# Layer normalisations applied by ScalarE instead of VectorE in a graph, LSTM and attention kernel

### Which function is being tuned?

```python
def _layernorm(x, axis=-1, eps=1e-05):
    m = jnp.mean(x, axis=axis, keepdims=True)
    v = jnp.var(x, axis=axis, keepdims=True)
    return (x - m) / jnp.sqrt(v + eps)

# _L0_gnn_ref: two graph layers, then LSTMs over windows of 1, 2, 3 and 4 times
    h = jax.nn.relu(jnp.einsum('ts,bsh->bth', adj, x @ Wg0 + bg0))
    h = jax.nn.relu(jnp.einsum('ts,bsh->bth', adj, h @ Wg1 + bg1))
    for p in range(1, MAX_SKIP + 1):
        ...
        last = _lstm_last(Wih[p - 1], Whh[p - 1], bih[p - 1], bhh[p - 1], wins)
        h = h.at[:, idx, :].set(last.reshape(Bv, nw, Hd))
# _L1_gnn_ref: masked attention with 4 heads of 32
    scores = jnp.einsum('bhid,bhjd->bhij', q, k) / np.sqrt(HEAD_DIM) + mask
    attn = jax.nn.softmax(scores, axis=-1)
    out = jnp.einsum('bhij,bhjd->bhid', attn, v)

    x = _layernorm(x + _L0_gnn_ref(x, adj, ...), axis=-1)
    x = _layernorm(x + _L1_gnn_ref(x, L1_gnn_W, adj), axis=-1)
```

### What does the change do?

The instruction that applies a normalisation moves from VectorE (subtract the mean, multiply by rstd) to ScalarE (an Identity activation with scale rstd and bias minus the mean times rstd, one per row). GpSimd keeps minus the mean in place of the mean, and computes the bias in one more instruction at the end of its chain, behind a semaphore of its own. The pieces keep their places in the static order. VectorE keeps the statistics.

```diff
--- before.py
+++ after.py
@@ -233,7 +233,7 @@
         return [(n, piece[1]) for n in ("turned_mm", "y_done")]
     if kind in ("stat1", "stat2"):
         n = kind[-1]
-        names = ("stats_done", "pair_done", "half_done", "square_done", "eps_done", "rstd_done")
+        names = ("stats_done", "pair_done", "half_done", "square_done", "eps_done", "rstd_done", "offset_done")
         return [(name + n, piece[1]) for name in names]
     if kind == "norm1":
         return [("x1_done", piece[1])]
@@ -381,7 +381,8 @@
         mean_sum, mean_gap, squares, squares_eps, half_gap, gap_square, var_eps = (
             sb(n, [P, QB], F32)
             for n in ("mean_sum", "mean_gap", "squares", "squares_eps", "half_gap", "gap_square", "var_eps"))
-        mean = sb("mean", [P, 2, GB], F32)
+        minus_mean = sb("minus_mean", [P, 2, GB], F32)
+        offset = sb("offset", [P, 2, GB], F32)
         rstd = sb("rstd", [P, 2, GB], F32)
         x1t_hi = sb("x1t_hi", [P, 2, W], F16)
         x1t_lo = sb("x1t_lo", [P, 2, W], F16)
@@ -571,7 +572,7 @@
         def _(pool):
             owned(pool, ["prob_lo_done", "z_done"])
             owned(pool, [name + n for n in "12" for name in ("pair_done", "half_done", "square_done", "eps_done",
-                                                             "rstd_done")])
+                                                             "rstd_done", "offset_done")])
             pool.memset(ident[:], 0.0).then_inc(consts_done, 1)
             pool.memset(ones_col[:], 1.0).then_inc(consts_done, 1)
             pool.memset(minus_half[:], -0.5).then_inc(consts_done, 1)
@@ -603,7 +604,7 @@
                     pool.tensor_tensor(mean_gap[:], even[:, :, 1], odd[:, :, 1], ALU.subtract)
                     pool.tensor_tensor(squares[:], even[:, :, 2], odd[:, :, 2], ALU.add).then_inc(S["pair_done" + n], 1)
                     pool.wait_ge(S["pair_done" + n], after("pair_done" + n, q, g))
-                    pool.tensor_tensor(mean[:, i, cut], mean_sum[:], half[:], ALU.mult)
+                    pool.tensor_tensor(minus_mean[:, i, cut], mean_sum[:], minus_half[:], ALU.mult)
                     pool.tensor_scalar(squares_eps[:], squares[:], 1.0 / D, EPS, ALU.mult, ALU.add)
                     pool.tensor_tensor(half_gap[:], mean_gap[:], half[:], ALU.mult).then_inc(S["half_done" + n], 1)
                     pool.wait_ge(S["half_done" + n], after("half_done" + n, q, g))
@@ -616,6 +617,9 @@
                     pool.wait_ge(S["eps_done" + n], after("eps_done" + n, q, g))
                     pool.tensor_tensor(rstd[:, i, cut], var_eps[:], minus_half[:],
                                        ALU.pow).then_inc(S["rstd_done" + n], 1)
+                    pool.wait_ge(S["rstd_done" + n], after("rstd_done" + n, q, g))
+                    pool.tensor_tensor(offset[:, i, cut], minus_mean[:, i, cut], rstd[:, i, cut],
+                                       ALU.mult).then_inc(S["offset_done" + n], 1)
                 return go
 
             def prob_low(g, q, b):
@@ -870,7 +874,7 @@
 
         @block.scalar
         def _(act):
-            owned(act, ["gate_act", "tanh_done", "hi_done", "expo_done"])
+            owned(act, ["gate_act", "tanh_done", "hi_done", "expo_done", "x1_done", "out_done"])
             def weights(g, n):
 
                 act.wait_ge(weights_mm, n + 1)
@@ -912,6 +916,24 @@
                 act.wait_ge(S[done], after(done, (c, s), g))
                 act.activation(tanh_c[:, c, 0:n], cell[:, c, 0:n], ACT.Tanh, scale=0.5).then_inc(S["tanh_done"], 1)
 
+            def normalise(n):
+                def go(g, q):
+                    i = int(n) - 1
+                    src, dst, at, done = (y, x1, q, "x1_done") if n == "1" else (z, result, q % 2, "out_done")
+                    act.wait_ge(S["offset_done" + n], after("offset_done" + n, q, g))
+                    if n == "2":
+
+                        act.wait_ge(out_stored[q % 2], (g * (NQ // 2) + q // 2 + 1) * 16)
+                    elif not (isinstance(g, int) and g == 0):
+
+                        act.wait_ge(S["z_done"], before("z_done", order_of("z_done", g)[0], g))
+                    for b in range(QB):
+                        r = q * QB + b
+                        ins = act.activation(dst[:, at * QB + b, :], src[:, at * QB + b, :], ACT.Identity,
+                                             bias=offset[:, i, r:r + 1], scale=rstd[:, i, r:r + 1])
+                    ins.then_inc(S[done], 1)
+                return go
+
             def high(kind):
                 def go(g, q):
                     dst = x1t_hi[:, q % 2, :] if kind == "turn" else part[kind, "hi"][:, q, :]
@@ -936,14 +958,14 @@
 
             run(act, {"weights": weights, "graph": graph, "cell_mm": gates, "cell_tanh": cell_tanh,
                       "turn": high("turn"), "query": high("query"), "key": high("key"), "value": value_high,
-                      "expo": expo})
+                      "expo": expo, "norm1": normalise("1"), "out": normalise("2")})
 
 
         @block.vector
         def _(dve):
             owned(dve, ["graph_evac0", "graph_evac1", "input_done", "forget_done", "cell_done",
                         "hidden_done", "hidden_hi", "hidden_lo", "y_done", "stats_done1", "stats_done2",
-                        "x1_done", "out_done", "mix_evac", "max_done", "shift_hi", "shift_lo",
+                        "mix_evac", "max_done", "shift_hi", "shift_lo",
                         "recip_done"])
             dve.wait_ge(small_in, 16 * SMALL)
             dve.tensor_tensor(b_sum[:], b_raw[:, 0, :], b_raw[:, 1, :], ALU.add).then_inc(prep_dve, 1)
@@ -1046,24 +1068,6 @@
                     ins.then_inc(S["stats_done" + n], 1)
                 return go
 
-            def normalise(n):
-                def go(g, q):
-                    i = int(n) - 1
-                    src, dst, at, done = (y, x1, q, "x1_done") if n == "1" else (z, result, q % 2, "out_done")
-                    dve.wait_ge(S["rstd_done" + n], after("rstd_done" + n, q, g))
-                    if n == "2":
-
-                        dve.wait_ge(out_stored[q % 2], (g * (NQ // 2) + q // 2 + 1) * 16)
-                    elif not (isinstance(g, int) and g == 0):
-
-                        dve.wait_ge(S["z_done"], before("z_done", order_of("z_done", g)[0], g))
-                    for b in range(QB):
-                        r = q * QB + b
-                        ins = dve.tensor_scalar(dst[:, at * QB + b, :], src[:, at * QB + b, :], mean[:, i, r:r + 1],
-                                                rstd[:, i, r:r + 1], ALU.subtract, ALU.mult)
-                    ins.then_inc(S[done], 1)
-                return go
-
             def low(kind):
                 def go(g, q):
                     hi, lo = ((x1t_hi[:, q % 2, :], x1t_lo[:, q % 2, :]) if kind == "turn"
@@ -1114,10 +1118,10 @@
                                   ALU.mult).then_inc(S["mix_evac"], 1)
 
             run(dve, {"weights": weights, "graph": graph, "cell_mm": new_cell, "cell_end": cell_end,
-                      "cell_out": cell_out, "stat1": moments_of("1"), "norm1": normalise("1"),
+                      "cell_out": cell_out, "stat1": moments_of("1"),
                       "turn": low("turn"), "query": low("query"), "key": low("key"), "value": value_low,
                       "score": row_maxima, "parts": parts, "shift": shift, "mix": mix,
-                      "stat2": moments_of("2"), "out": normalise("2")})
+                      "stat2": moments_of("2")})
 
 
 INPUTS = ["x", "adj", "L0_gnn_Wg0", "L0_gnn_bg0", "L0_gnn_Wg1", "L0_gnn_bg1", "L0_gnn_Wih", "L0_gnn_Whh",
```

### Where does the old version spend its time?

The page is one execution under the profiler, slowest core; times in us unless marked ns, Lnnn a source line. Parts: engine busy times, 40 slices in busy tenths (PEclk is TensorE's granted clock), DMA queues, the critical chain, the costliest instruction groups (busy, mean ns, idle before and its releaser), DMA issues.

```text
span 1118.5 us, 21091 instructions
## 1 busy us (share of the span) xinstructions
PE 937.3 (84%) x7770; PEld 628.4 (56%) x7770; DVE 884.2 (79%) x1973; ACT 640.5 (57%) x1194; POOL 387.4 (35%) x789
## 2 busy tenths in 40 slices
PE   5999899878998799978998799978998869875653
PEld 3657556665576556665576555755566635554332
DVE  3476887888978988789878878789888899888545
ACT  3777676547665476555765376654765556542311
POOL 3000400465016620366015640266104660266146
PEclk9999999999999899998999889998999889986775
DMA  7100133002320133001330023101320013100311
GB/s 183 39 10 11 39 76 77 11 20 71 74 56 21 38 88 73 14 19 57 78 75 11 20 78 77 47 21 37 78 57 12 11 53 90 30 21 20 78 37 39
DMA packets 88424, 54.47 MB, mean 49 GB/s; under 512 B 9954, under 2 KB 88324, under 8 KB 88324
## 3 DMA queue, kind: packets, MB, share of 16 engines
q1 hardware_dynamic: 86212, 52.09, 18.6%
q10 hardware_dynamic: 2112, 1.05, 0.3%
HBM read 19.28 MB, written 8.39 MB: 25 GB/s over the span
## 4 chain that ended last, share of the span: by engine, by line
PE 48%; DVE 23%; POOL 10%; SPq 9%; issue 5%; ACT 3%; DMA 1%; POOLq 0%; DVEq 0%; ACTq 0%
SPq L548 8%; PE ps_gate L743 6%; PE ps_gate L745 6%; PE ps_gate L744 5%; PE ps_gate L748 3%; PE ps_gate L750 3%; PE ps_gate L749 3%; PE ps_graph L710 3%; POOL rstd L617 2%; DVE result L1062 2%; POOL prob_lo L624 2%; DVE hidden L1016 2%; PE ps_graph L713 2%; PE ps_graph L715 2%; DVE stats L1045 2%
## 5 line engine op out<-in xcount | busy, mean ns | idle before, releaser
L905 ACT ACTIVATE gate<-ps_gate,bias_half 128x512 f32<-128x512 f32 (+2 forms) x448 | 251.4, 561 | 121.0 <-PE ps_gate L750 99.4
L624 POOL TENSOR_TENSOR prob_lo<-prob_t 128x512 f16<-128x512 f32 x128 | 137.0, 1076 | 445.5 <-ACT prob_t L931 445.4
L743 PE MATMUL ps_gate<-state_hi,w_hi 128*128 128x256 f16 (+2 forms) x528 | 166.2, 315 | 7.0 <-DVE run_lo L1026 5.8
L745 PE MATMUL ps_gate<-state_lo,w_hi 128*128 128x256 f16 (+2 forms) x528 | 166.0, 314 | 0.0
L744 PE MATMUL ps_gate<-state_hi,w_lo 128*128 128x256 f16 (+2 forms) x528 | 165.7, 314 | 0.0
L1016 DVE SCALAR_TENSOR_TENSOR hidden<-gate,tanh_c 128x256 f32<-128x256 f32 (+2 forms) x176 | 103.6, 589 | 44.8 <-ACT tanh_c L913 43.8
L913 ACT ACTIVATE tanh_c<-cell 128x256 f32<-128x256 f32 (+2 forms) x176 | 90.0, 512 | 80.3 <-DVE cell L1008 55.6
L748 PE MATMUL ps_gate<-run_hi,w_hi 128*128 128x256 f16 (+2 forms) x384 | 119.6, 311 | 0.0
L749 PE MATMUL ps_gate<-run_hi,w_lo 128*128 128x256 f16 (+2 forms) x384 | 119.3, 311 | 0.0
L905 ACT ACTIVATE gate<-ps_gate,bias 128x256 f32<-128x256 f32 (+2 forms) x176 | 100.2, 569 | 32.8 <-PE ps_gate L750 28.9
L750 PE MATMUL ps_gate<-run_lo,w_hi 128*128 128x256 f16 (+2 forms) x384 | 119.0, 310 | 0.0
(11 more groups left out here) (196 smaller groups left out, 2390.4 us busy)
## 6 DMA issues: line engine op xcount, KB each, us to landing
y<-in_x SPq DMA_DIRECT2D x32, 256.0 KB, 3.1
query_stack<-query_hi SPq DMA_DIRECT2D x128, 64.0 KB, 2.0
key_stack<-key_hi SPq DMA_DIRECT2D x128, 64.0 KB, 2.0
out<-result SPq DMA_DIRECT2D x32, 256.0 KB, 2.2
x_in<-in_x SPq DMA_DIRECT2D x28, 256.0 KB, 3.1
query_stack<-query_lo SPq DMA_DIRECT2D x64, 64.0 KB, 2.0
key_stack<-key_lo SPq DMA_DIRECT2D x64, 64.0 KB, 2.0
x_in<-in_x ACTq DMA_DIRECT2D x4, 256.0 KB, 4.4
```

Source lines behind the costliest of these rows:

```text
L624: pool.tensor_tensor(prob_lo[:, b, :, :], prob_t[:, b, :, :], prob_hi[:, b, :, :], ALU.subtract).then_inc(S["prob_lo_done"], 1)
L743: pe.matmul(o, w_hi[:, w, :], columns(src_hi, c, s), start=True, stop=False)
L745: mm = pe.matmul(o, w_hi[:, w, :], columns(src_lo, c, s), start=False, stop=t == 0)
L905: act.activation(gate[:, c, i, 0:n], gate_bank(g, c, s, i), ACT.Tanh, bias=bc[:, w:w + 1], scale=scale).then_inc(S["gate_act"], 1)
```

### What were the times without the change?

| what | value |
|---|---|
| median of 3 runs | 1119.02 us (1118.3 to 1123.24) |
| the profiled execution's own time | 1120.93 us |
| its span | 1118.5 us |
| mean granted TensorE clock | 0.927 |
| TensorE matmuls busy | 937.3 us (84%) |
| VectorE busy | 884.2 us (79%) |
| ScalarE busy | 640.5 us (57%) |
| GpSimd busy | 387.4 us (35%) |
| chain that ended last, by engine | TensorE 48%, VectorE 23%, GpSimd 10%, SyncE's queue 9%, ScalarE 3% |

### What did the forecast say?

No single engine was taken to bound the steady groups; TensorE's idle time was largely VectorE being late. Relief 14 us, plus 3 in the tail, minus 3 for GpSimd's chain, made 14 us: 1105 us, range 1086 to 1127.

### Did it help?

The kernel now needs 3.2% more time.

The change made the kernel slower. It took 1154.79 us (median of 4 runs, 1152.68 to 1158.68) against 1118.66 us for the kernel before, measured again beside it; the ratio is 1.0317 with a 95% interval of 1.0293 to 1.0341. The profiled execution has a span of 1150.9 us, against 1118.5 us before, at the same mean granted clock of 0.927.

What follows compares the result with a forecast made beforehand.

Steps and rivals of the forecast that it cites:

- The work that moves: 256 scale-and-shift instructions leave VectorE, 88.1 us; ScalarE receives them at about 0.31 us each, 79 us in all.
- ScalarE idles 50 us per group: Room on ScalarE for the moved activations, estimated at 10 us per group against 50 us idle.
- The way to the other side: In-order ScalarE, held by GpSimd before normalisations, delays gates and exponentials: 1119 + 32 + 8 - 14 - 10, about 1135 us; slower 0.23.
- The 0.5 us: ScalarE's wait for GpSimd at a normalisation, about 0.5 us at most of the 64 places.
- the 10 us that the same sum took off again: The last term, - 10, in the sum for the slower outcome, 1119 + 32 + 8 - 14 - 10, about 1135 us.
- The 14 us from VectorE's relief: Steady stretch: VectorE, relieved of a tenth of its work, gives back about a quarter of TensorE's 58 us of waits.
- its three waits for it: TensorE's steady-stretch waits for VectorE: row maxima 30.5 us, low half of the state 14.7 us, x 12.8 us.
- The offset and the tail: Last 40 us: about 3 us gained on result; longer GpSimd chain to x: 8 groups at about 0.4 us, 3 us lost.

### Why was the prediction wrong?

The prediction was 1105 us, with 0.62 for faster; the kernel took 1154.79 us, 3.2% slower than before. The main cause is where the second normalisation stands in ScalarE's fixed order. It stands directly behind a chain of small GpSimd instructions that ends in the offset, and in front of the tanh of the LSTM recurrence and of the exponentials. ScalarE idles 92.7 us there over the run (VectorE at its own place for it: 22.9 us), and then spends 1.65 us per quad on the activations before it gets to what stands behind them. With the same instructions and only three of the four places per group moved later in ScalarE's order, the kernel took 1108.78 us, 0.9909 of the time before. Those three had been held 0.35, 2.59 and 2.00 us in a steady group. The fourth, the last piece of a group, had been held 5.58 us, was not moved, and was still held 4.04 us. So the place of a hold counted for more than its length.

Point by point:

- **The work that moves.** By the prediction VectorE was to lose 88 us, and lost 96.3 us. ScalarE's part was estimated at 79 us, 0.31 us for each activation, from a line through two tanh sizes. It gained 91.9 us: one lasts 0.48 us, and four in a row take 1.65 us, as one starts 0.39 us after another. The estimate was a quarter too low for a row of four, which isn't what decided the outcome. The Trainium skill, "ScalarE: Activation LUTs", section "Rules for kernel authors", gives about 0.3 us for an activation with a bias operand and about 0.83 ns for each element; an estimate from that page for 128 elements is 0.41 us, near the 0.39 us from start to start here.
- **"ScalarE idles 50 us per group" as room for it.** This is the step that failed. The prediction took the room from ScalarE's average idle time, and its sum held nothing for the added work or for a wait on ScalarE. For the work alone that is nearly right: with the same activations put into the kernel before on constant data, waiting for no other engine, the time rose by 0.42%. For the wait alone it is right too: with ScalarE only waiting for rstd at these places, the time was 0.9974 of before, although rstd ended 67 us of ScalarE's waits. With both, the work behind the wait, it was 1.023, where the two add up to 1.0016. The wait uses up the idle time in which the work was to be done, and the work then delays what stands behind it. In the changed kernel one tanh started 3.9 us after its input was ready, and VectorE waited 3.73 us for it.
- **The way to the other side.** As its rival the prediction named the mechanism, that ScalarE in its order is held by GpSimd's chain, with 1135 us, and gave slower a chance of 0.23. It added up a wait and a separate price for the work, where the runs show that neither costs much without the other. It priced the wait at 0.5 us for each of 64 places. Measured were 38 waits of 102.3 us in all, 2.7 us each, 30 of them at the second normalisation. The 0.5 us had no row behind it, and neither had the 10 us that the same sum took off again. The trace of the kernel before showed how long VectorE waited at its own place, 2.0 us each time. In the fixed order ScalarE has less to do between the statistics and this place than VectorE, most clearly in the fourth quad, where VectorE has further LSTM pieces and is not held in any of the six steady groups, while ScalarE is held 5.58 us. In a steady group GpSimd's chain took 3.3 us from its first instruction to the end of rstd.
- **The 14 us from VectorE's relief.** With less work on VectorE, TensorE was to get back a quarter of its three waits for it; no row gave the quarter. TensorE's waits for the row maxima and for the low half of the state were 34.3 and 16.2 us over the whole span, and became 39.2 and 8.4 us. Most of the gain in one was lost in the other, and TensorE's wait for ScalarE's exponentials grew from 11.8 to 39.8 us. With the three places moved later that wait is 14.5 us, and the kernel is 0.91% faster than before, 11 us. That is near the size that was forecast, but the granted clock was higher too, 0.942 to 0.946 in its four runs against 0.928 to 0.935 in those of the kernel before beside them, and TensorE's busy time 928.2 us against 937.3 us. How much of the 11 us is VectorE's relief and how much the clock was not separated.
- **The offset and the tail.** The last 40 us were to gain 3 us, as four instructions of result would take 1.3 us on ScalarE in place of 3.75 us on VectorE (the difference is 2.45 us). They took 1.65 us, but ScalarE waits up to 7.59 us for the offset there, and from the first x of the last group to the end the kernel takes 91.1 us instead of 88.6 us. TensorE's wait for x hardly changed (18.1 us before and 16.3 us after, in the larger of its two groups of such waits), which speaks for a small cost of the longer GpSimd chain on the way to x, priced at 3 us. That cost by itself was not measured.

Both normalisations share the loss unevenly. With the first alone on ScalarE the kernel took 1125.23 us (1.0049), with the second alone 1143.56 us (1.0216). The first is computed at a group's start, where ScalarE waits only 9.6 us in all for it. The two halves add up to 1.0265 of the 1.0317. What the rest is made of stays open, as does the separate price of the 0.25 us product that makes the offset; all 64 products are in the kernel with the three places moved, at 0.9909. With the wait and the work put into the kernel before, where VectorE still applies both normalisations and there is no product, the time was 1.023 of before.

On order, the Trainium skill, "Perfetto Trace Analysis", section "Tensor Engine Instruction (MATMUL, LD_WEIGHTS)", says that ScalarE, VectorE and GpSimd are strict first in, first out. This case agrees: the tanh whose input was ready at 494.15 us started at 498.04 us, behind a result that was held for 2.59 us.

### What carries over to other kernels?

Before work moves to an engine with idle time, look at the place in that engine's order that it will get, and ask when the engine arrives there and when the input does. A wait and a piece of work that are each free can be dear in series, as 0.9974 and 1.0042 became 1.023 here. When an operation changes engines, its place in the new engine's order has to be chosen anew: three places moved a few pieces later turned 1.0317 into 0.9909. The longest hold is not always the first to move: here the one of 5.58 us, with no tanh of its group's LSTM behind it, could stay.

### What did the runs show of the hardware that was not expected?

The instruction that applies the second normalisation has a steady length on ScalarE and not on VectorE. The lengths of one instruction (min, median, max in ns), before and after:

```profile
L1062 DVE TENSOR_SCALAR result<-z,mean,rstd x128: 328/338/1078, 212.6 to 1115.5; 128x128 f32<-128x128 f32 x128
```

```profile
L932 ACT ACTIVATE result<-z,offset,rstd x128: 477/478/494, 213.7 to 1147.6; 128x128 f32<-128x128 f32 x128
```

The long ones on VectorE lie beside GpSimd's large elementwise instructions (prob_lo and z in the rows below). In the trace of the kernel before, 25 of the 128 took over 0.4 us, and each of them ran while GpSimd was in such an instruction. The other 103 overlap none, and neither do the 128 of the first normalisation on VectorE, which all took 328 to 373 ns. At 1087.82 us before, four of them take 3.75 us, while GpSimd runs this:

```profile
1087.76 2.04 POOL L624 TENSOR_TENSOR prob_lo<-prob_t 128x512 f16<-128x512 f32 x2
1089.75 0.74 POOL L630 TENSOR_TENSOR z<-mixed,x 128x256 f32<-128x256 f32 x1
1090.45 1.04 POOL L624 TENSOR_TENSOR prob_lo<-prob_t 128x512 f16<-128x512 f32 x1
```

After the change the same GpSimd instructions run from 1118.79 us, beside four activations that take 1.65 us. The Trainium skill, "SBUF — State Buffer", section "Who interferes with whom", says that VectorE in a two-port mode and GpSimd take turns on one pair of ports, whole instructions at a time, and that ScalarE is not concerned. The rows agree for VectorE, which got through four instructions, 0.94 us each on average, while GpSimd ran four, and for ScalarE. GpSimd's own rows don't show its turns: they have the same lengths beside ScalarE (2.04, 0.73 and 1.04 us) as beside VectorE (2.04, 0.74 and 1.04 us). That VectorE ran in such a mode here isn't shown.
